# Latent attention on one core: output parts of a batch placed elsewhere, and the first rows loaded and normalised one tile at a time

### Which function is being tuned?

```
x = x + _L0_attn_ref(_layernorm(x, axis=-1), Wq_down, Wq_up, Wkv_down, Wkv_up, Wo, gq, gkv)

cq = rmsnorm(x @ Wq_down, gq);  Q = cq @ Wq_up                 # 16 heads of 32
ckv = x @ Wkv_down;             K_nope, V = rmsnorm(ckv[..., :341], gkv) @ Wkv_up
Q_rope, K_rope are turned by cos/sin tables                    # 16 of the 32 columns
attn = softmax(q @ k.T / sqrt(32) + causal mask)
out  = (attn @ V) @ Wo
```

### Which lines change?

Three parts.

1. **Order.** In quarter 0 of each batch place 0 has `qs`, place 1 `qa`, place 2 `qb` and `kn`. The output parts of the batch before go one each into places 3, 4 and 5, and the fourth into place 0 of the next quarter, ahead of its first two `x` uses. For the last batch none of them is in quarter 12: the output parts of batch 2 go into places 0 and 2 of quarters 13 and 14.
2. **Buffer.** As `a_o` of batch 2 is read until quarter 14, the last batch's results are written to `a_xT`, which no one reads by then, and the last output parts read them there. The wait for the `w` matmuls in `settle` falls away for the last batch.
3. **Start.** Batch 0's rows come as four transfers, the first ahead of `cst`, three behind it. Statistics, reciprocal root and normalisation run per tile: statistics of tiles 0 and 1, normalise 0, statistics 2, normalise 1, statistics 3, normalise 2 and 3, and then the casts of the constants. PE waits for the casts only after `O.first`; POOL waits for `cst` after its four roots.

```
+    def down(b):
+        return [("w", b - 1, y) for y in range(4)] if 0 < b < B - 1 else []
...
         if r == 0:
-            q1 = self.project(b)["q1"]
-            return q1[0:2] if p == 0 else q1[2:4] if p == 1 else [("w", b - 1, p - 2)] if b else []
+            q1, w = self.project(b)["q1"], self.down(b)
+            return (q1[0:1], q1[1:2], q1[2:4], w[0:1], w[1:2], w[2:3])[p]
         if b + 1 == B:
-            return []
+            return {(1, 0): [("w", b - 1, 0)], (1, 2): [("w", b - 1, 1)], (2, 0): [("w", b - 1, 2)], (2, 2): [("w", b - 1, 3)]}.get((r, p), [])
         n = self.project(b + 1)
         if r == 1:
-            return (n["x"][0:2], n["x"][2:4] + n["c"][0:1], n["c"][1:2], n["k"][0:1], n["k"][1:2], [])[p]
+            return (self.down(b)[3:4] + n["x"][0:2], n["x"][2:4] + n["c"][0:1], n["c"][1:2], n["k"][0:1], n["k"][1:2], [])[p]
...
 def latent_sp(e, S, a, M, G):
+    e.dma_start(G.X[:, 0, :], x[0][:, 0, :]).then_inc(S["x0_0"], 16)
     e.dma_start(G.cst[:, :], a["cst"]).then_inc(S["cst"], 16)
-    e.dma_start(G.X[:, 0:4, :], x[0]).then_inc(S["x0"], 16)
+    for t in range(1, 4):
+        e.dma_start(G.X[:, t, :], x[0][:, t, :]).then_inc(S[f"x0_{t}"], 16)
...
     e.wait_ge(S["cst"], 16)
-    e.wait_ge(S["cb"], 1)
     for use in O.first:
         spare(use)
+    e.wait_ge(S["cb"], 1)
...
-            e.matmul(ps[:, (6, 7, 0, 1)[y], :], M.o[:, k, y * 128:y * 128 + 128], M.wo[:, k, :], start=k == 0, stop=False)
+            e.matmul(ps[:, (6, 7, 0, 1)[y], :], M.xT[:, k, y * 128:y * 128 + 128], M.wo[:, k, :], start=k == 0, stop=False)
...
+    def first_stats(t):
+        e.wait_ge(S[f"x0_{t}"], 16)
+        ln_stats_dve(e, S, dv, G, range(t, t + 1))
...
-        e.wait_ge(S["ln_rstd"], b + 1)
+        e.wait_ge(S["ln_rstd"], b + 4 if b else t_i + 1)
...
-        if b and c == 0:
+        if 0 < b < B - 1 and c == 0:
             e.wait_ge(S["a_wp"], 4 * b)
...
-        e.tensor_tensor(M.o[:, c, :], ps[:, 4, :], M.rec[:, :], ALU.mult).then_inc(S["a_o"], 1)
+        e.tensor_tensor((M.o if b + 1 < B else M.xT)[:, c, :], ps[:, 4, :], M.rec[:, :], ALU.mult).then_inc(S["a_o"], 1)
...
-    e.wait_ge(S["cst"], 16)
-    for j, c in enumerate((C_ID, C_MASK, C_U, C_ONE)):
-        t = e.tensor_copy(G.cb[:, j, :], G.cst[:, c:c + 128])
-    t.then_inc(S["cb"], 1)
-    stats(0)
+    for t_i in range(2):
+        first_stats(t_i)
     for use in O.first:
         spare(use)
+        if use in (("x", 0, 0), ("x", 0, 1)):
+            first_stats(use[2] + 2)
+        if use == ("x", 0, 3):
+            e.wait_ge(S["cst"], 16)
+            for j, c in enumerate((C_ID, C_MASK, C_U, C_ONE)):
+                t = e.tensor_copy(G.cb[:, j, :], G.cst[:, c:c + 128])
+            t.then_inc(S["cb"], 1)
...
+    for t_i in range(4):
+        ln_rstd_pool(e, S, G, range(t_i, t_i + 1), t_i + 1)
     e.wait_ge(S["cst"], 16)
-    ln_rstd_pool(e, S, G, range(0, 4), 1)
```

More of the change, by code:

```diff
@@ L121, in project @@
                 "iv": [("kr", b), ("ssn", b), ("ivq", b), ("ivk", b)], "q0": up(0), "q1": up(1), "v": [("v", b, t) for t in range(4)]}
+    @staticmethod
+    def down(b):
+        return [("w", b - 1, y) for y in range(4)] if 0 < b < B - 1 else []
     def place(self, s, p):
@@ L384, in latent_pe @@
         for k in range(3):
-            e.matmul(ps[:, (6, 7, 0, 1)[y], :], M.o[:, k, y * 128:y * 128 + 128], M.wo[:, k, :], start=k == 0, stop=False)
+            e.matmul(ps[:, (6, 7, 0, 1)[y], :], M.xT[:, k, y * 128:y * 128 + 128], M.wo[:, k, :], start=k == 0, stop=False)
     e.wait_ge(S["a_o"], O.N)
     for y in range(4):
-        e.matmul(ps[:, (6, 7, 0, 1)[y], :], M.o[:, 3, y * 128:y * 128 + 128], M.wo[:, 3, :], start=False, stop=True).then_inc(S["a_wp"], 1)
+        e.matmul(ps[:, (6, 7, 0, 1)[y], :], M.xT[:, 3, y * 128:y * 128 + 128], M.wo[:, 3, :], start=False, stop=True).then_inc(S["a_wp"], 1)
 def latent_act(e, S, M, G):
@@ L680, in latent_pool @@
             if 0 <= s < O.N and b < B and s % 4 == 0 and p == 3:
-                ln_rstd_pool(e, S, G, range(4 * b, 4 * b + 4), b + 1)
+                ln_rstd_pool(e, S, G, range(4 * b, 4 * b + 4), b + 4)
 class CrossOrder:
```

### Where does the old version spend its time?

The page is one execution under the profiler, slowest core; times in us unless marked ns, Lnnn a source line. Parts: engine busy times, 40 slices in busy tenths (PEclk is TensorE's granted clock), DMA queues, the critical chain, the costliest instruction groups (busy, mean ns, idle before and its releaser), DMA issues.

```text
span 3510.5 us, 47291 instructions
## 1 busy us (share of the span) xinstructions
PE 3135.9 (89%) x17554; PEld 2141.0 (61%) x17587; DVE 1935.9 (55%) x3349; ACT 1541.3 (44%) x2738; POOL 1349.2 (38%) x1271
## 2 busy tenths in 40 slices
PE   7899886899897789999995899988999999988898
PEld 3344432433333458888884788877887877855565
DVE  3454444677775634444444544455555556557776
ACT  1222221577776324444442344433455544435554
POOL 2324232333321655665664533454434444310000
PEclk9899898799998899999997899999999999999999
DMA  3000000000002125665665101122022233020000
GB/s 116 1 1 1 1 1 7 6 1 1 1 1 71 37 88 189 198 201 189 199 199 164 49 25 30 49 78 85 25 85 79 85 109 109 30 78 7 13 13 19
DMA packets 148007, 231.56 MB, mean 66 GB/s; under 512 B 12314, under 2 KB 70511, under 8 KB 147524
## 3 DMA queue, kind: packets, MB, share of 16 engines
q1 hardware_dynamic: 130372, 178.15, 15.7%
q0 software_dynamic: 17408, 50.38, 4.9%
HBM read 180.16 MB, written 48.33 MB: 65 GB/s over the span
## 4 chain that ended last, share of the span: by engine, by line
PE 56%; DVE 16%; ACT 7%; issue 6%; POOL 1%; DMA 1%; SPq 0%; POOLq 0%; ACTq 0%; DVEq 0%; another core or an unknown queue 0%
PE ps L1370 10%; PE ps L1372 9%; PE ps L1371 9%; PE ps L829 3%; PE ps L840 3%; PE ps L797 2%; PE ps L2395 2%; DVE d_PTl L2042 2%; DVE d_mx L2027 2%; PE ps L1090 2%; PE ps L2425 2%; PE ps L2414 1%; ACT d_PTh L1899 1%; DVE d_qk L2019 1%; ACT d_qk L1884 1%
## 5 line engine op out<-in xcount | busy, mean ns | idle before, releaser
L2217 POOL TENSOR_SCALAR d_P<-d_P,d_rv 128x128 f32<-128x128 f32 (+3 forms) x256 | 302.2, 1191 | 548.6 <-DVE d_rv L2035 548.3
L937 DVE TENSOR_REDUCE b_mx<-ps 128x2 f32<-128x1024 f32 x256 | 312.4, 1224 | 115.9 <-PE ps L818 114.1
L904 ACT ACTIVATE b_PT<-ps 128x512 f32<-128x512 f32 x512 | 278.5, 600 | 62.3 <-PE ps L829 58.2
L1492 POOL TENSOR_TENSOR x_wl<-x_wr,x_wh 128x1024 fp32r<-128x1024 f32 x96 | 227.5, 2401 | 185.6 <-ACT x_wh L1416 185.5
L1892 ACT ACTIVATE d_P<-ps,d_nb 128x128 f32<-128x128 f32 (+3 forms) x256 | 135.1, 528 | 253.4 <-DVE d_nb L2029 249.4
L829 PE MATMUL ps<-b_Q,b_KT 64*128 64x512 f32 x512 | 208.3, 469 | 19.6 <-ACT b_PT L904 19.5
L1370 PE MATMUL ps<-d_xh,d_wh 128*128 128x512 f32 x512 | 215.7, 421 | 1.4 <-DVE d_xl L2004 1.4
L818 PE MATMUL ps<-b_KT,b_Q 64*128 64x512 f32 x512 | 205.1, 482 | 4.0 <-DVE b_mx L937 3.1
L1372 PE MATMUL ps<-d_xh,d_wl 128*128 128x512 f32 x512 | 204.1, 399 | 0.0
L2042 DVE TENSOR_TENSOR d_PTl<-ps,d_PTh 128x384 fp32r<-128x384 f32 (+1 forms) x192 | 114.9, 599 | 159.7 <-ACT d_PTh L1899 159.3
L1371 PE MATMUL ps<-d_xl,d_wh 128*128 128x512 f32 x512 | 202.2, 395 | 0.0
(11 more groups left out here) (378 smaller groups left out, 8383.9 us busy)
## 6 DMA issues: line engine op xcount, KB each, us to landing
x_wr<-in_L_ffn_w SPq DMA_DIRECT2D x32, 1024.0 KB, 7.9
eoscr<-x_eo SPq DMA_DIRECT2D x32, 1024.0 KB, 5.4
x_wr<-in_L_ffn_w SPq DMA_DIRECT2D x32, 512.0 KB, 8.6
d_w<-in_L_attn_W_Q SPq DMA_DIRECT2D x32, 256.0 KB, 3.3
d_w<-in_L_attn_W_K SPq DMA_DIRECT2D x32, 256.0 KB, 4.5
d_w<-in_L_attn_W_V SPq DMA_DIRECT2D x32, 256.0 KB, 5.3
d_wo<-in_L_attn_W_O SPq DMA_DIRECT2D x16, 512.0 KB, 5.6
d_cmb<-in_wgT SPq DMA_DIRECT2D x16, 512.0 KB, 3.9
```

What stands on the lines that cost most here:

```text
L904: e.activation(M.PT[:, half, v % 2, 2 * p + y, :], ps[:, 4 + y, :], ACT.Exp, scale=0.25).then_inc(S["b_ex"], 1)
L937: e.tensor_reduce(M.mx[:, r % 2, q, :], ps[:, 2 * (t % 2):2 * (t % 2) + 2, :], AX.X, ALU.max).then_inc(S["b_mx"], 1)
L1492: e.tensor_tensor(M.wl[:, z, k:k + 2, :], W.wr[:, z, k:k + 2, :], M.wh[:, z, k:k + 2, :].bitcast(F32), ALU.subtract).then_inc(S["x_wl"], 1)
L2217: e.tensor_scalar(P, P, M.rv[:, y, q:q + 1], None, ALU.mult).then_inc(S["d_nm"], 1)
```

### How fast was the old version?

| | us |
|---|---|
| median of 3 runs | 3533.98 |
| lowest and highest of them | 3522.2, 3544.41 |
| the profiled execution | 3511.81 |
| its span, first to last instruction | 3510.5 |
| the latent stage in it | 0 to about 601 |

### What did the forecast say?

In the latent stage, PE's work bounds quarters with uses; DVE's maxima, ACT's exponentials and POOL's addition pace those without. Terms 3.7 + 1.75 + 0.75 + 7.7 + 1.7 + 14.5 = 30.1 us off 3534.0 gave 3504, range 3487 to 3526.

### Faster or slower?

Faster: a run takes 1.0% less time than it did.

| | before | changed |
|---|---|---|
| median us (4 runs each) | 3529.57 | 3494.45 |
| lowest to highest | 3522.2 to 3544.41 | 3488.31 to 3496.36 |
| the profiled execution | 3511.81 | 3488.31 |
| its span | 3510.5 | 3487.0 |
| latent stage ends at | 601 | 566 |

The ratio is 0.9899, with a 95% interval of 0.9876 to 0.9922: 35 us, or one per cent. In two later groups of runs the changed kernel stood at 0.9878 (0.9853 to 0.9903) and 0.9900 (0.9882 to 0.9917).

The account below looks back on a forecast made before the run.

Parts of the forecast that it names:

- the second rival: Whole kernel: full clock in quarters 0, 8, 12 to 14, start 4.2, warmed last output parts; 34 to 36 us, chance 0.18.
- the signs named: New profile: first projection near 13.2 us, stage end near 571, quarter 12 within 26, differences outside the stage within run scatter.
- Start, 3.7 forecast: Before the first projection: loads and statistics by tile let it start at 13.2 instead of 16.94, 3.7 us.
- the slack that the forecast names: Start: DVE reaches the last tile's statistics at 8.9, so that tile can land 1.5 us late at no cost.
- A fixed cost paid one load behind the other: Start: some 2 us per load, paid in series, would turn the gain into a loss of about 1 us.
- Batch 0, 1.75 and 0.75: Quarter 0 of batch 0: moved uses save net 1.75 us, and half the low clock behind the filled pause 0.75.
- Quarters 4 and 8, 3.85 each and 1.7: Quarters 4 and 8: `turned` 6.1 us earlier less 2.25 for the fourth `w`; 1.7 more from a slow `w` in quarter 8.
- The named price of 0.4 us for the second `x`: Place 0 of the quarter after 4 or 8: second `x` waits about 0.4 us for DVE to read the moved `w`.
- The last batch, 14.5: Quarters 12 to 14: 6.1 + 1.7 + 3.55 + 2.15 + 1.15 - 1.2 + 1.1 = 14.5 us, from emptied places, filled pauses and clock.
- The same difference set against the timed median: Whole kernel: the 30.1 us summed against the profiled 3511.8 taken off the timed median, 3534.0, giving 3504.
- The slower one: Quarters 12 to 15: pauses spread over all four keep the clock low; at 0.64 the kernel is at 3537, chance 0.03.
- The rule of the Trainium skill: Filled pauses: activity lifts TensorE's clock, so all low-clock time returns, 9 instead of 6.75 us, sum 32.4.

Follow-up runs that it names:

- the seventh experiment: Kernel before plus four sets of four unread matmuls in places 0 and 2 of quarters 13 and 14; stage end 604.7 us, two stretches 9.64 or 9.65 us.

### Why was the prediction right, and where it was off?

The forecast was 3504 us, 30.1 below before; measured were 35.1 below, 3494.45 (before's own median moved from 3534.0 to 3529.6 with a fourth run). The sign held, and so did the mechanisms in quarters 4, 8 and 12 to 14. The size left the forecast's 24 to 34 and fell among the second rival's 34 to 36, but by luck rather than for its reasons: the clock did come back in full where pauses were filled, but the last output parts were not faster, the start's gain came through in one trace of three, and 5.7 us came from a place that no rival named. The stage end was forecast near 571; the three traces have 566.3, 570.6 and 570.1, the latter two close because an unnamed gain in quarters 6 and 10 and a lost start offset each other. Of the signs named, quarter 12 takes 26.6 us and not 26, and the routing stage differs by 13. A forecast gain of 30 us was 0.85% of the time, so it was put down as most likely within one per cent; the measured ratio lies just beyond, with an interval on both sides of 0.99.

**Start, 3.7 forecast.** 3.2 to 3.9 at the projection in three traces of the changed kernel (13.8, 13.0 and 13.3). It follows the second tile: that one's statistics began at 6.33, 5.56 and 5.85, and the projection 7.46 us behind them each time, where the forecast had 7.6 and 5.6. So a late second tile is paid in full; the slack that the forecast names is the last tile's alone. The step that failed is the silent one behind it: that an earlier projection is an earlier first exponential. That came 4.4, 0 and 0 us earlier, and 1.2 of it is quarter 0's new place 0. A fixed cost paid one load behind the other, which the prediction had weighed by the Trainium skill (DMA: Bandwidth & Descriptors, Latency and other measured facts), did not appear: no trace of the changed kernel has its projection later than 13.8.

**Batch 0, 1.75 and 0.75.** 1.2 from place 0 and 2.0 from places 1 and 2: 3.2. The clock came back in full, not by half.

**Quarters 4 and 8, 3.85 each and 1.7.** `turned` starts 9.38 us after the first exponential; the forecast had 9.15. To the next quarter's first exponential: 3.2 and 4.9 us instead of 3.85 and 5.55. Two terms were off: `turned` came 5.7 us sooner, not 6.1 (1.16 from place 0, 4.56 from places 1 and 2), and the fourth `w` costs 2.5, not 2.25. The named price of 0.4 us for the second `x` was right (0.35):

```profile
235.37 0.66 PE L233 MATMUL ps<-cst,a_xn 128*128 128x128 f32 x4 [0.35 <-DVE X L554]
```

**The last batch, 14.5.** 15.3, the pieces in order: 7.4 (forecast 7.8), 3.5 (3.55), 2.2 (2.15), 1.15 (1.15), -1.2 (-1.2), 2.3 (1.1). Only the last was mis-sized by more than 0.4: quarter 14's clock came back wholly, where I had taken half.

**What had no term: 5.7 us.** Quarters 6 and 10 take 15.47 us from first to second exponential in the changed kernel, 17.00 and 19.78 before. I had searched for low clock only where the change fills a pause. These stretches in the kernel before, quarter 10 and then quarter 6:

```profile
420.01:439.79 19.78, 17.43 (x100) 9.21 (x104) 9.35 (x12) 3.14 (x4) 3.69 (x3) 0.65 0.00 1
282.89:299.89 17.00, 15.00 (x100) 7.24 (x103) 9.33 (x12) 3.14 (x4) 3.68 (x3) 0.70 0.00 1
```

Quarters 2, 6 and 10 of the kernel after, the same code in all three:

```profile
139.71:159.58 19.87, 17.70 (x100) 9.10 (x104) 9.36 (x12) 3.14 (x4) 3.69 (x3) 0.64 0.00 0
273.33:288.80 15.47, 11.29 (x100) 5.84 (x103) 9.33 (x12) 3.15 (x4) 3.69 (x3) 1.00 0.00 1
402.54:418.01 15.47, 13.63 (x100) 6.81 (x103) 9.33 (x12) 3.15 (x4) 3.69 (x3) 0.78 0.00 1
```

The pause of 2.08 us before `kr` lies just ahead of each of them, and one or two more lie inside, before the diagonals' matmuls and before `qs`; the change touches none. They last 15.5 to 19.9 us in the kernels that keep them. Only when they begin has changed. Low clock alone does not lengthen them: quarter 6 with clock 1.00 and quarter 10 with 0.78 take the same 15.47, quarter 6 pausing 1.31 and 2.86 us and quarter 10 only 0.64 and 1.21. The five traces with the change's order and VectorE's list as in the change have 15.5 in quarter 6 each time, but in quarter 10 only four of them, and 18.46 once; with the result ahead of the products the same order has 16.5 and 18.9; and quarter 6 of the kernel with filled pauses, whose code is that of before up to there, has 19.88 where before has 17.00. Why the changed order meets the clock well there is not settled: filled pauses ahead of it, or mere timing. With the two stretches' 1.5 and 4.3 us goes another 1.5 in the last places of quarter 9, and the stretch behind quarter 10's gave 1.6 back.

So the latent stage's 34.8 us in the first trace are the forecast's 30.1, with 0.2 more in the start and batch 0, 1.3 less in quarters 4 and 8, 0.8 more in the last batch, these 5.7, and 0.7 less in the tail, whose 24 matmuls take 12.52 us instead of 11.88.

**The median.** The same difference set against the timed median was the right choice, for a reason that I did not know: 13 of the 22 us by which the profiled run of before was fast lie in the routing stage.

**The rivals.** The slower one did not come: PE is busy 84% from quarter 12 to 15, and the clock 0.98. The rule of the Trainium skill (TensorE: Matmul & The Clock Gate, Part 1), that activity lifts the clock and idling lowers it, gave 32.4 against my 30.1. Where the two differed, behind the filled pauses of quarters 0 and 14, all the low-clock time came back, and the filled pauses of the seventh experiment agree too, with 9.64 us at clock 1.00 for 11.92 at 0.64. That its sum was the nearer to 35.1 is luck, since it has no term for quarters 6 and 10 either; and the two traces of `kr` show that a pause lowers the clock in one execution and not in the next.

### What carries over to other kernels?

Where work is spread over the pauses of a pipeline, ask of each place which engine ends last, and look at the other engines' lists too: having VectorE do the result before the products gave 13 us alone, with no matmul moved, where the whole change gave 35. Of a pause, count what follows it at low clock, and count it as a range, since the same pauses, from `kr` to `qs`, cost 0 or 4 us from one execution to the next. And before a small gain is read from two traces, take a second trace of the unchanged kernel, and compare stage by stage.

### What did the runs show of the hardware?

TensorE's granted clock may be low behind a pause of 2.08 us and may not, with the same instructions before it: `kr` took 1.09 and 1.81 us in two executions of one kernel, and the stage 566.3 and 570.6. Two executions of the kernel before agreed within 0.3 us over the same stage, but a third, with the same code up to quarter 12, came to it 4.1 us later. At quarter 6 of the changed kernel PE paused for 2.08, 1.31 and 2.86 us, one after the other, and the clock was 1.00 throughout. One stretch of fixed code, the one from first to second exponential of quarters 2, 6 and 10, took from 15.46 to 19.90 us over the eleven traces that have it unchanged. Quarters 5 and 9 took 14.30 us from first to second exponential in each of the fourteen traces; quarter 1, the same code, took from 14.30 to 15.80.

Added matmul work can shorten a stretch: 8.89 us of PE work lasted 9.64 us, where 8.64 recorded us of less work had lasted 11.92.

A root of one column took GpSimd 0.56 to 0.81 us, where four columns took 1.02.
